# Strip attentions: contraction over whole strips, a later RMS scaling, and value products in two blocks

## The diff under test

The two kinds of score matmuls contract over all 32 partitions of a strip, where they took 8 or 24 (differential) and 16 (rope), and 9, 25 and 17 for the shifted scores. Since the spare column of the query rows then takes part in the first scores as well, VectorE clears it at the start of each batch. The value products of the first key tile are issued a slot before those of the other three, and what follows them moves a slot later. `apply_rms` comes nine slots after the rows instead of five, and the output transposes of the differential stage eleven instead of eight.

```diff
     V_LAG = LANES + E_LAG + 1
-    ROWS_LAG = V_LAG + 2
-    RMS_LAG = ROWS_LAG + 5
-    OUT_LAG = ROWS_LAG + (8 if kind == "differential" else 2)
+    V_GAP = 1
+    ROWS_LAG = V_LAG + V_GAP + 2
+    RMS_LAG = ROWS_LAG + 9
+    OUT_LAG = ROWS_LAG + (11 if kind == "differential" else 2)
...
-            plan += [(u * LANES + V_LAG, "values", b, at), (u * LANES + ROWS_LAG, "rows", b, at)]
+            plan += [(u * LANES + V_LAG + V_GAP, "values", b, at), (u * LANES + ROWS_LAG, "rows", b, at)]
...
-                if n >= 2:
+                if n >= 2 and what != "values":
                     wait_drained(pe, *plan[n - 2][1:])
...
-                    last = values(bank, b, part)
+                    last = values(bank, b, part, range(1, NT))
...
             def scores(lane):
-                rows = slice(STRIP * j, STRIP * j + STEP * m + dk)
+                rows = slice(STRIP * j, STRIP * (j + 1))
...
             def shifted_scores(lane):
-                rows = slice(STRIP * j, STRIP * j + STEP * m + dk + 1)
+                rows = slice(STRIP * j, STRIP * (j + 1))
...
-            def values(bank, b, part):
+            def values(bank, b, part, tiles):
...
-                after(pe, exp_done, LANES * (u + 1))
-                for i in range(NT):
+                for i in tiles:
...
                 if 0 <= slot - E_LAG < lanes:
                     shifted_scores(slot - E_LAG)
+                u, at = divmod(slot - V_LAG, LANES)
+                if at == 0 and 0 <= u < units:
+                    n = number[("values", *divmod(u, per_batch))]
+                    assert plan[n - 2][0] < slot
+                    wait_drained(pe, *plan[n - 2][1:])
+                    after(pe, exp_done, LANES * (u + 1))
+                    values(m_bank(n), *divmod(u, per_batch), range(1))
                 for f in due(slot):
                     fill(*f)
...
+                if (what, part) == ("q", 0):
+                    for m in range(maps):
+                        at = STEP * m + dk
+                        nc.vector.memset(q_rows[:, b % 2, :, :, at:at + 1], 0.0)
```

More of the change, by code:

```diff
@@ L1714, in shifted_scores @@
                     after(pe, exp_done, lane - len(E_BANKS) + 1)
-                rows = slice(STRIP * j, STRIP * j + STEP * m + dk + 1)
+                rows = slice(STRIP * j, STRIP * (j + 1))
                 s = b * NG + g
-                strip = slice(STRIP * j, STRIP * (j + 1))
                 bank = c.bank[:, E_BANKS[lane % len(E_BANKS)], :]
@@ L1721, in shifted_scores @@
                         first = at + part * STRIP
-                        nc.tensor.matmul(bank[:, first:first + STRIP], future[strip, part, :], eye[strip, :],
+                        nc.tensor.matmul(bank[:, first:first + STRIP], future[rows, part, :], eye[rows, :],
                                          start=(at == 0 and part == 0), stop=False, skip_group_check=True)
```

## The computation

```python
# differential, T = 512, H = 16, hd = 8 (k and v repeated over pairs of heads)
scores = q @ k.T                       # (1, 2 * H, T, T), causal
probs = softmax(scores).reshape(B, H, 2, T, T)
aw = probs[:, :, 0] - lam * probs[:, :, 1]
attn = aw @ v                          # v has 16 columns
attn = attn * rsqrt(mean(attn * attn, -1) + 1e-6) * g_subln * (1 - LAMBDA_INIT)
out = attn @ Wo + bo
# rope, T = 512, H = 16, d_head = 16
q, k = apply_rope(q, cos, sin), apply_rope(k, cos, sin)
probs = softmax(where(causal, q @ k.T / 4, -inf))
out = (probs @ v) @ Wo.T
```

## Where the time went without the edit

| | before |
|---|---|
| median of 3 runs | 4116.94 us (4112.19 to 4117.27) |
| profiled execution | 4117.61 us, span 4115.9 us |
| mean granted TensorE clock over the span | 0.878 |
| PE busy | 3637.3 us (88%) |
| DVE busy | 2083.7 us (51%) |
| ACT busy | 1318.5 us (32%) |
| `scores`, differential, PE (L1702) | 321.7 us, x1024 |
| `shifted_scores`, differential, PE (L1725) | 309.3 us, x1024 |
| `scores`, rope, PE (L1702) | 171.4 us, x512 |

### Its profile

One profiled execution on the slowest core, in us unless ns is written; L12 is line 12 of the kernel. 1 busy time (PEld: TensorE's weight loads), 2 busy tenths in 40 slices (PEclk: granted clock), 3 DMA queues, 4 the chain that ended last, 5 costly groups with the idle time before them and its releaser, 6 DMA issues. The chain is left out here.

```text
span 4115.9 us, 58932 instructions
## 1 busy us (share of the span) xinstructions
PE 3637.3 (88%) x21072; PEld 2190.9 (53%) x21108; DVE 2083.7 (51%) x5905; ACT 1318.5 (32%) x3253; POOL 433.6 (11%) x996
## 2 busy tenths in 40 slices
PE   8999999975999999557777777899997999799998
PEld 5656565653656655344545544444444665544444
DVE  4444444553555554468778796333334443433333
ACT  2333233320334343128586684100001334210000
POOL 0000000001010111105152342000001000000000
PEclk9999999986667766579999999999997887899999
DMA  2111111100000000010000001122110000112211
GB/s 66 48 37 46 40 46 36 46 29 12 1 1 1 2 1 1 6 39 2 2 2 2 2 2 50 15 43 42 31 16 13 1 1 1 49 23 39 43 31 31
DMA packets 34787, 92.37 MB, mean 22 GB/s; under 512 B 6244, under 2 KB 11492, under 8 KB 31976
## 3 DMA queue, kind: packets, MB, share of 16 engines
q1 hardware_dynamic: 31464, 80.69, 8.4%
q0 software_dynamic: 3072, 8.39, 0.7%
HBM read 69.93 MB, written 2.10 MB: 17 GB/s over the span
## 5 line engine op out<-in xcount | busy, mean ns | idle before, releaser
L1880 DVE CUSTOM_DVE_ANT_0 differential_added<-bank,differential_mask 128x384 f32<-128x384 f32 (+3 forms) x512 | 230.1, 488 | 245.8 <-PE bank L1702 240.8
L1702 PE MATMUL bank<-differential_k_strip,differential_q_strip 24*128 24x384 f32 (+7 forms) x1024 | 321.7, 620 | 18.7 <-DVE differential_q_rows L1880 17.9
L1725 PE MATMUL bank<-differential_q_strip,differential_k_strip 9*128 9x512 f32 (+7 forms) x1024 | 309.3, 591 | 0.0
L1116 ACT ACTIVATE splat_probs<-bank,splat_neg_max 128x128 f32<-128x128 f32 (+3 forms) x512 | 270.3, 544 | 41.7 <-DVE splat_neg_max L1310 40.0
L2332 ACT ACTIVATE moe_silu<-bank 128x512 f32<-128x512 f32 x64 | 38.2, 597 | 739.0 <-PE bank L2227 739.0
L696 DVE COPY big_pT<-bank 128x128 f32<-128x128 f32 (+3 forms) x256 | 125.7, 491 | 290.1 <-PE bank L546 288.9
L1786 ACT ACTIVATE differential_pT<-bank 128x512 f32<-128x512 f32 (+1 forms) x384 | 185.3, 524 | 229.6 <-PE bank L1725 228.5
L523 PE MATMUL bank<-x_normed_T,big_w 128*128 128x512 f32 x512 | 250.7, 614 | 0.0
L1310 DVE TENSOR_REDUCE splat_neg_max<-bank 128x1 f32<-128x128 f32 (+3 forms) x512 | 225.8, 483 | 35.3 <-PE bank L1005 35.0
L639 ACT ACTIVATE big_probs<-bank,big_neg_max 128x128 f32<-128x128 f32 (+3 forms) x256 | 134.3, 527 | 336.2 <-DVE big_neg_max L683 336.2
L2220 PE MATMUL bank<-moe_xeT,moe_w 128*128 128x512 f32 x512 | 236.8, 605 | 0.0
(11 more groups left out here) (362 smaller groups left out, 7550.4 us busy)
## 6 DMA issues: line engine op xcount, KB each, us to landing
big_w<-in_big_w SPq DMA_DIRECT2D x64, 449.0 KB, 3.2
moe_w<-in_moe_w SPq DMA_DIRECT2D x16, 1248.0 KB, 5.7
moe_rep<-moe_softT SPq DMA_DIRECT2D x128, 128.0 KB
big_wo<-in_big_wo POOLq DMA_DIRECT2D x64, 128.0 KB, 2.3
moe_sw<-in_moe_shared SPq DMA_DIRECT2D x2, 1088.0 KB, 5.2
x_resid<-in_x SPq DMA_DIRECT2D x1, 2048.0 KB, 8.4
out<-x_resid SPq DMA_DIRECT2D x1, 2048.0 KB, 7.5
splat_pT<-in_splat_pos SPq DMA_DIRECT2D x1, 1024.0 KB, 6.9
```

The source lines that it names most:

```text
L1116: nc.scalar.activation(probs[m][:, n % (LAG + 1), 0:width], c.bank[:, 2 * m + n % DEEP, 0:width], ACT.Exp, bias=neg_max[m][:, n:n + 1], ac ...
L1702: last = nc.tensor.matmul(c.bank[:, S_BANKS[lane % len(S_BANKS)], at:at + (i + 1) * P], q_strip[rows, s % 2, i * P:(i + 1) * P], k_strip[m ...
L1725: last = nc.tensor.matmul(bank[:, at:at + T - i * P], k_strip[m][rows, s % 3, i * P:(i + 1) * P], q2_strip[rows, s % 2, i * P:T], start=Fa ...
L1880: last = nc.vector.tensor_tensor_reduce(added[:, lane % len(S_BANKS), at:at + width], bank[:, at:at + width], mask[:, T - width:T], 1.0, - ...
```

## Expected

It took TensorE, at its granted clock, to bound both strip stages. Half of 235 us of returnable half-speed time, 117 us, plus some 10 us of waits made 127 us: 4117 - 127 = 3990 us, range 3920 to 4085.

## Measured

New time over old: 0.9647, so faster.

The changed kernel takes 3969.6 us (median of 4 runs, 3967.24 to 3971.83) against 4114.77 us before on the same chip: ratio 0.9647, 95% interval 0.963 to 0.9664, or 145 us less.

What follows compares the result with a forecast made beforehand.

Steps and rivals of the forecast that it cites:

- the waits, counted at 10 us: Both strip stages: less standing of TensorE was to save some 10 us, added to the clock's share of the gain.
- the clock, counted at 117 us: Both strip stages: fuller strips keep TensorE's clock up longer, returning 117 us, half of a possible 235 us.
- That TensorE sets the pace of both stages: Differential and rope stretches: TensorE busy 560.6 of 580 and 319.6 of 320 us, VectorE and ScalarE each under half.
- That the clock falls although TensorE never stops: Rope stage: the clock fell with TensorE always busy, during strip matmuls of 16 and 17 rows; average 0.79.
- The forecast's other way for the clock to fall: Differential group end: TensorE stood 1.12 us, waiting through VectorE for GpSimd's square root; half speed followed for 18 us.
- The later scaling takes most of the 17.1 us of waits away: Differential group ends: moving the RMS scaling later removes most of 17.1 us of waits and, with them, clock drops.
- I count half: Both strip stages: 117 of 235 us return, since projections, transposes and the chain between engines still break the flow.
- The eight small clears on VectorE, two a batch, cost a few us: Clears of the spare column on VectorE: eight, two a batch, cost a few us, off the path.
- Splitting the value products adds no work: Value products of the strip stages: the split adds no work and gives the other engines score work sooner.
- The rival forecast for the other side: Strip stages: added rows hold zeros or do not count, clock stays, split values block opens waits: 4130 us; slower 0.06.
- Its split block: Within the rival: the values block, split over two slots, holds its bank longer and opens new waits.

## Review

### Why the prediction was right

The forecast was 3990 us with 3920 to 4085 and faster; the kernel took 3969.6 us. Direction, range and mechanism held. Two terms of its sum were off, to opposite sides: the waits, counted at 10 us, gave nothing, and the clock, counted at 117 us, gave the whole 145. The 117 was half of what full speed throughout could return, and that half was chosen and not worked out from rows, so it is partly luck that the sum came within 20 us.

The main cause: contracting over all 32 rows of a strip keeps TensorE's clock at full speed. The full contraction alone, in the kernel before, took 3968.5 us of 4114.7, the whole gain, with clocks of 0.86 and 0.99 instead of 0.71 and 0.79. Everything else of the change without it took 4150.6 us. The gain is the clock and not quicker matmuls: at clock 1.00 a score matmul of 384 columns in rope took 522 ns with 17 rows and with 32. That TensorE sets the pace of both stages, the first step of the forecast, is borne out: with its clock up, the stages shrank by 87.4 and 62.0 us while the other engines' busy times stayed.

That the clock falls although TensorE never stops was read from the rope stage, and this is what carried the forecast. Rope is the clean case, with no RMS and no group-end pause: before and after, TensorE was busy over 99% of the stretch, once at 0.79 with 16 and 17 rows, once at 0.98 with 32.

The forecast's other way for the clock to fall, a pause of TensorE at a group end of the differential stage with half speed behind it, was misread. In the kernel before, TensorE had 14 such pauses between 1080 and 1660 us, and at 11 of them the clock was at half already when the pause began. So it was at the one that the forecast showed: full speed until 1217.5 us, half speed from 1218.0 us with TensorE still busy, and the pause only from 1218.6 us:
```profile
1214.50:1217.50 3.00, 3.00 (x51) 1.96 (x49) 2.16 (x8) 1.59 (x4) 0.00 (x0) 1.00 0.00 0
1218.00:1218.60 0.60, 0.60 (x4) 0.31 (x1) 0.53 (x4) 0.44 (x1) 0.00 (x0) 0.50 0.00 0
1218.60:1219.70 1.10, 0.00 (x1) 0.00 (x0) 1.07 (x8) 0.60 (x1) 0.96 (x1) 0.50 0.00 0
```
With the full contraction alone the order turns round: all 14 pauses, of 1.45 us, began at full speed, and half speed followed each. With the whole change half speed follows some of them only; behind the 1.44 us pause that begins at 1106 us the clock is 1.00 from 1108 to 1126 us.

The Trainium skill, TensorE: Matmul & The Clock Gate, section "HAM oscillation — how this bites in real kernels", explains the drops by gaps in which TensorE idles, gaps longer than any of these pauses. Half speed behind the pauses with the full contraction goes in that direction, but rope does not: by gaps alone its clock should have been full before, and it was 0.79. The measurement decides: here the rows counted as well as the gaps.

What was wrong on the way:
- "The later scaling takes most of the 17.1 us of waits away", the waits of TensorE at the group ends, and drops of the clock with them: it took none. The waits are 21.9 us now. The step that failed took the pause for a wait on GpSimd's power. The timeline after shows that it is VectorE's own block, from the division by the sums over squares and means to the product with `g_subln`, 3.1 us in a row (1103.88 to 1106.97), which the change leaves where it was. In the kernel before, too, VectorE waited for GpSimd at only one of the 15 scalings between 1080 and 1660 us (total, times, longest):
```profile
DVE differential_attn L1913 <- POOL differential_rms L1964: 3.6, 1, 3.6
```
The later scaling pays for another reason: with it put back to five slots, VectorE waits 9.6 us instead of 3.6 us for GpSimd in the shorter slots, and the kernel takes 3981.9 us.
- "I count half" of the 235 us that the half-speed time could return, 117 us: too careful. The clock gave back the whole 145 us, as the full contraction alone shows. In rope the half-speed time went from 134 us to (1 - 0.98) x 2 x 254 = 10 us, and half of that difference, 62 us, is what the stage lost. In the differential stage it went from 336 to (1 - 0.93) x 2 x 493 = 69 us; half of that difference is 134 us, and the stage lost 87. So in rope all came back, and in the differential stage about two thirds; what holds the rest there was not tried.
- "The eight small clears on VectorE, two a batch, cost a few us": rope has four more, and all twelve took 1.3 us together.
- "Splitting the value products adds no work": no columns, but it costs some time. A timeline row pair of the rope stage at full clock shows it, in the changed kernel (two blocks) and then in the kernel with the full contraction alone (one block):

```profile
3191.91 1.07 PE L1735 MATMUL bank<-rope_pT,rope_v_rows 128*32 128x512 f32 x8
3194.06 1.50 PE L1735 MATMUL bank<-rope_pT,rope_v_rows 128*32 128x384 f32 x24
...
3207.91 1.50 PE L1735 MATMUL bank<-rope_pT,rope_v_rows 128*32 128x384 f32 x24
```
```profile
3193.90 2.36 PE L1736 MATMUL bank<-rope_pT,rope_v_rows 128*32 128x512 f32 x32
3207.26 2.36 PE L1736 MATMUL bank<-rope_pT,rope_v_rows 128*32 128x512 f32 x32
```
The blocks take 1.07 + 1.50 = 2.57 us instead of 2.36, and from one unit's block to the next pass 13.85 us instead of 13.36 (3194.06 to 3207.91, 3193.90 to 3207.26). Not every step got longer: from the last unit of a batch to the first of the next it is 26.63 us instead of 28.05, and the whole rope stage took 304.9 us with the split and 302.7 without, 2.2 us more. In the differential stage the split and the later scaling pay this back by keeping the clock up behind the group ends: from 1074 to 1520 us it had a clock of 0.96 and 5017 recorded matmuls, with the full contraction alone 0.87 and 4820:
```profile
1074.00:1520.00 446.00, 425.53 (x5017) 272.51 (x5014) 270.78 (x1143) 214.34 (x424) 53.61 (x54) 0.96 0.01 2
```
```profile
1074.00:1520.00 446.00, 426.10 (x4820) 275.26 (x4822) 260.67 (x1099) 204.31 (x408) 53.66 (x54) 0.87 0.01 2
```
That lead is mostly gone at the end of the stage: in the changed kernel the clock was at half speed from about 1524 to 1554 us, and the stage is 549.0 us against 554.6. So the split and the later scaling together came to nothing measurable: 3969.6 us with them, 3968.5 without. Each alone can be told from the changed kernel with the scaling put back to five slots: it differs from the full contraction alone by the split, its slot and output transposes four slots later, and took 3981.9 us. These cost about 13 us, then, and the later scaling returns about 12 of them. Why the clock stays low in that tail was not tried.

The rival forecast for the other side, that rows of zeros do not count and the clock stays, fell: the rows added in rope beyond the 17th hold only zeros in both operands, and its clock rose to 0.98. Its split block did cost time where the rows stayed narrow, 36 us with the rest of the change, but in rope as a lower clock, 0.73 against 0.79 with TensorE busy 325.6 of 327 us, and not as waits of TensorE.

### What to carry to other kernels

When TensorE is busy all the time and its granted clock is still below 1, look at how many rows its matmuls contract: padding the contraction to the whole strip with rows that add zero costs no columns, and here returned 145 of 4115 us. Judge each part of such a change by itself: the contraction had the whole gain, while all the rest, the split of the value products with its later slots and the later scaling, cost 36 us when the contraction was narrow. And before moving a wait, read what the waiting engine did just before: the pause laid to GpSimd was VectorE's own block. Read as well which came first where a slow clock stands beside a pause: in the kernel before, the clock had fallen first at 11 of 14 pauses.

### What the runs showed of the hardware that was not expected

- Rows that hold only zeros raise the clock as well: rope went from 0.79 to 0.98 with 15 rows of zeros added.
- The gain is not even in the rows: from 16 to 24 rows rope's clock went from 0.73 to 0.96, and to 0.98 at 32 (all with split value products); the differential stage had 0.70 with its old rows (8 and 24, 9 and 25), 0.79 with 24 or 25 throughout, and 0.93 with 32.
- With full strips and nothing else changed, half speed followed each of TensorE's 14 pauses of 1.45 us in the differential stage; with narrow strips it had set in before 11 of 14.
- Splitting a block of value products that use all 128 rows, with the slot that this adds, lowered the clock where the strips were narrow: 0.79 to 0.73 in rope.
